# A DLRM tower on one core: two picked fields picked by halves of the batch, and new engine orders

**Profiler page.** One profiled execution on the slowest core, in us unless ns is written; L12 is line 12 of the kernel. 1 busy time (PEld: TensorE's weight loads), 2 busy tenths in 40 slices (PEclk: granted clock), 3 DMA queues, 4 the chain that ended last, 5 costly groups with the idle time before them and its releaser, 6 DMA issues.

```text
span 113.1 us, 3861 instructions
## 1 busy us (share of the span) xinstructions
PE 98.5 (87%) x1574; PEld 66.5 (59%) x1574; DVE 80.1 (71%) x254; ACT 58.1 (51%) x170; POOL 72.8 (64%) x79
## 2 busy tenths in 40 slices
PE   3899699999999999999674939989996798998992
PEld 3633254545555445444552638988784697884990
DVE  1396999999799999920069998963497769785021
ACT  4200405774403707711899997834598569483211
POOL 2777777877777787777767776777777777100000
PEclk9999999999999999999999999999999999999999
DMA  1899999999951112112212322122122112100000
GB/s 53 204 332 383 383 383 398 409 382 395 255 170 45 51 52 46 46 46 62 58 48 52 74 54 52 46 71 51 52 58 64 52 46 61 38 0 6 0 0 1
DMA packets 6802, 14.08 MB, mean 124 GB/s; under 512 B 3073, under 2 KB 4097, under 8 KB 6402
## 3 DMA queue, kind: packets, MB, share of 16 engines
q1 hardware_dynamic: 4482, 9.13, 23.0%
q0 software_dynamic: 2304, 4.72, 15.4%
HBM read 13.84 MB, written 0.00 MB: 122 GB/s over the span
## 4 chain that ended last, share of the span: by engine, by line
POOL 54%; issue 17%; PE 16%; DMA 5%; DVE 4%; POOLq 1%; ACT 1%
POOL rows L279 49%; POOL last_rows L285 5%; PE acc L787 5%; PE gram L770 5%; DMA last_rows<-joined,last_at 3%; PE top L801 2%; DVE pair_dots L395 2%; PE top L808 2%; DMA ids_sb<-in_ids_dram 2%; PE turned L739 1%; PE top L815 1%; POOLq L118 1%; DVE vecs L304 1%; ACT pair_dots L572 1%; DVE y_sb L415 1%
## 5 line engine op out<-in xcount | busy, mean ns | idle before, releaser
L279 POOL DMA_INDIRECT rows<-in_tbl_dram,ids_sb x54 | 55.1, 1020 | 17.5 <-issue 16.2
L395 DVE COPY_PREDICATED pair_dots<-over,gram 27x64 f32<-27x64 int32 (+2 forms) x128 | 27.0, 211 | 12.3 <-ACT pair_dots L572 10.2
L572 ACT ACTIVATE pair_dots<-gram 27x64 f32<-27x64 f32 (+1 forms) x128 | 26.6, 208 | 8.5 <-PE gram L770 3.5
L354 DVE TENSOR_SCALAR onehot<-wanted,row 128x512 bf16<-128x512 int16 x64 | 20.8, 384 | 3.6 <-ACT wanted L572 1.7
L572 ACT ACTIVATE vecs<-turned 128x512 f32<-128x512 f32 (+3 forms) x15 | 14.9, 1022 | 11.6 <-PE turned L730 11.5
L285 POOL DMA_INDIRECT last_rows<-joined,last_at x18 | 17.0, 943 | 5.5 <-issue 5.5
L572 ACT ACTIVATE vecs<-top 128x512 f32<-128x512 f32 x8 | 9.7, 1212 | 20.8 <-PE top L717 20.8
L703 PE MATMUL top<-onehot,table 128*128 128x512 bf16 x64 | 15.7, 379 | 1.6 <-DVE onehot L354 1.4
L787 PE MATMUL acc<-pair_dots,w_pair 128*128 128x128 f32 x128 | 15.6, 278 | 0.8 <-DVE pair_dots L395 0.8
L787 PEld LDWEIGHTS acc<-pair_dots,w_pair 128*128 128x128 f32 x128 | 14.7, 192 | 1.7 <-issue 1.7
L710 PE MATMUL top<-onehot,rest 128*128 128x512 bf16 x64 | 15.3, 379 | 0.1
(11 more groups left out here) (42 smaller groups left out, 71.7 us busy)
## 6 DMA issues: line engine op xcount, KB each, us to landing
table<-chunks SPq DMA_DIRECT2D x7, 512.0 KB, 10.4
pair_dots<-dense_rows SPq DMA_DIRECT2D x1, 1024.0 KB, 15.9
w_pair<-pair_weights SPq DMA_DIRECT2D x1, 1024.0 KB, 18.4
w_again<-dense_weights SPq DMA_DIRECT2D x1, 1024.0 KB, 21.3
wanted<-ids_by_field SPq DMA_DIRECT2D x1, 896.0 KB, 7.4
rows<-in_tbl_dram,ids_sb POOLq DMA_INDIRECT x54, 3.7
table<-chunks SPq DMA_DIRECT2D x4, 128.0 KB, 2.6
w_sb<-in_W_top_dram SPq DMA_DIRECT2D x1, 512.0 KB
```

Source lines behind the costliest of these rows:

```text
L279: pool.indirect_dma_start(out=rows[:, t, n, :], out_offset=None, in_=tables[f], in_offset=bass.IndirectOffsetOnAxis(ap=ids_sb[:, t, f:f + ...
L354: dve.tensor_scalar(chunk_rows(m, c), wanted[:, m, :], row[:, c:c + 1], None, ALU.is_equal).then_inc(onehot_made, 1)
L395: last = dve.copy_predicated(dot_cells(t, h, q, g, j, w - j), rows_over.to_broadcast([N, w - j, HALF]), gram_cells(t, h, q, RUN * g + j - ...
L572: return act.activation(dst, src, ACT.Copy)
```

**Starting point.**

- time, median of 3 runs: 114.23 us (113.75 to 115.56)
- the profiled execution, its own time: 114.91 us
- its span: 113.1 us
- PE busy: 98.5 us (87%)
- DVE busy: 80.1 us (71%)
- ACT busy: 58.1 us (51%)
- POOL busy: 72.8 us (64%)

**Task.**

```python
e = jnp.stack([tbl_f[ids[:, f]] for f in range(26)], axis=1)          # 512 x 26 x 128
combined = jnp.concatenate([dense[:, None, :], e], axis=1)            # 512 x 27 x 128
inter = jnp.einsum('bnd,bmd->bnm', combined, combined)[:, TRIU_I, TRIU_J]
h = jnp.concatenate([dense, inter, dense], axis=1)                    # 512 x 607
h = jnp.maximum(h @ W_top1 + b_top1, 0.0)                             # 607 -> 512
h = jnp.maximum(h @ W_top2 + b_top2, 0.0)                             # 512 -> 256
y = h @ W_top3                                                        # 256 -> 1
```

**Patch.** For fields 6 and 7 of the picked eight, TensorE's products and ScalarE's copy are done per half of the batch: tiles 0 and 1 first, tiles 2 and 3 as jobs of their own behind the first Gram of tile 0. The Grams of tiles 0 and 1 wait for eight of the now ten placements, those of tiles 2 and 3 for all. One-hot matrices and the parts of the tables are made as before. The lists of VectorE, ScalarE and TensorE are put in a new order, and the spare products in the middle of the kernel (4 + 1 + 7 + 3) are gone but for one in a new place; the four single ones ahead of tile 3's pair products stay.

```diff
+SPLIT = 2
+JOBS = len(FOUND) + SPLIT
+def job(m, h):
+    if h is None:
+        return m
+    return m + h * SPLIT
+def job_tiles(h):
+    return slice(0, 4) if h is None else slice(2 * h, 2 * h + 2)
...
-        def chunk_rows(m, c):
-            return onehot[:, m % 2, c * batch:(c + 1) * batch]
+        def chunk_rows(m, c, h=None):
+            if h is None:
+                return onehot[:, m % 2, c * batch:(c + 1) * batch]
+            return onehot[:, m % 2, c * batch + h * batch // 2:c * batch + (h + 1) * batch // 2]
+        def picked_columns(bank, h):
+            return bank[:, :] if h is None else bank[:, 0:batch // 2]
...
-            def place_picked(m):
-                act.wait_ge(rows_picked, m + 1)
-                copy(vecs[:, :, :, 1 + len(GATHERED) + m].rearrange("d t p -> d (t p)"), picked[m % 2][:, :]
+            def place_picked(m, h=None):
+                act.wait_ge(rows_picked, job(m, h) + 1)
+                copy(vecs[:, job_tiles(h), :, 1 + len(GATHERED) + m].rearrange("d t p -> d (t p)"), picked_columns(picked[m % 2], h)
...
-                if m >= 2 and first == 0:
-                    pe.wait_ge(picked_placed, m - 1)
+                if job(m, h) >= 2 and first == 0:
+                    pe.wait_ge(picked_placed, job(m, h) - 1)
...
-                    pe.wait_ge(picked_placed, len(FOUND))
+                    pe.wait_ge(picked_placed, len(FOUND) if t < tiles // 2 else JOBS)
```

TensorE's list from the sixth picked field to the first pair products (the last argument of a pick is now the half):

```diff
-            pick_high(6, 0, 8)
-            transposes(1, 1)
-            pick_rest(6, 0)
-            pick_rest(6, 1)
+            pick_high(6, 0, 8, 0)
+            pick_rest(6, 0, 0)
+            pick_rest(6, 1, 0)
+            pick_low(6, 0, 0)
+            pick_low(6, 1, 0)
+            pick_high(7, 0, 3, 0)
             transposes(1, 2)
-            pick_low(6, 0)
-            pick_low(6, 1)
-            pick_high(7, 0, 8)
+            pick_high(7, 3, 8, 0)
+            pick_rest(7, 0, 0)
+            pick_rest(7, 1, 0)
+            pick_low(7, 0, 0)
+            pick_low(7, 1, 0)
+            pick_high(6, 0, 5, 1)
             transposes(1, 3)
-            pick_rest(7, 0)
-            pick_rest(7, 1)
-            pick_low(7, 0)
-            pick_low(7, 1)
+            grams(0, 0)
+            pick_high(6, 5, 8, 1)
+            pick_rest(6, 0, 1)
+            pick_rest(6, 1, 1)
+            pick_low(6, 0, 1)
             transposes(1, 4)
-            grams(0, 0)
-            spare_products(acc[0], 4)
             grams(0, 1)
+            pick_low(6, 1, 1)
+            pick_high(7, 0, 8, 1)
+            grams(1, 0)
             transposes(2, 0)
-            spare_products(acc[0], 1)
-            grams(1, 0)
+            pick_rest(7, 0, 1)
+            pick_rest(7, 1, 1)
+            pick_low(7, 0, 1)
+            pick_low(7, 1, 1)
+            grams(1, 1)
             transposes(2, 1)
-            spare_products(acc[0], 7)
-            grams(1, 1)
-            transposes(2, 2)
             pair_products(0, 0)
             pair_products(0, 1)
...
             third_layer(0)
-            pair_products(1, 1)
+            second_layer_begun(1)
+            grams(2, 1)
             transposes_last(0)
-            grams(2, 1)
             transposes_last(1)
-            spare_products(top[1], 3)
+            second_layer_ended(1, 0)
+            second_layer_ended(1, 1)
             transposes_last(2)
-            second_layer_begun(1)
             transposes_last(3)
             grams_last(0)
```

VectorE's list at its end (`keep` copies a tile's results out of PSUM):

```diff
             lay_over(3, 1, 2)
+            lay_over(3, 1, 3)
             keep(2)
-            lay_over(3, 1, 3)
             first_layer(3)
             keep(3)
```

More of the change, by code:

```diff
@@ L431, in _ @@
             compare(1, 2)
+            take_rest(1, 0)
+            take_rest(1, 1)
             compare(1, 3)
@@ L435, in _ @@
             compare(1, 6)
-            take_rest(1, 0)
             compare(1, 7)
[L438 to L441, removed]
             compare(2, 0)
@@ L446, in _ @@
             compare(2, 4)
+            take_low(1, 0)
+            take_low(1, 1)
             compare(2, 5)
@@ L449, in _ @@
             compare(2, 7)
+            take_rest(2, 0)
+            take_rest(2, 1)
+            take_low(2, 0)
+            take_low(2, 1)
             compare(3, 0)
-            take_rest(2, 1)
             compare(3, 1)
-            take_low(2, 0)
-            take_rest(3, 0)
             compare(3, 2)
-            take_rest(3, 1)
-            take_low(2, 1)
             compare(3, 3)
@@ L460, in _ @@
             compare(3, 5)
+            take_rest(3, 0)
+            take_low(3, 0)
+            take_rest(3, 1)
+            take_low(3, 1)
             compare(3, 6)
             compare(3, 7)
-            take_low(3, 0)
-            take_low(3, 1)
             compare(4, 0)
@@ L468, in _ @@
             compare(4, 3)
-            take_rest(4, 0)
             compare(4, 4)
             compare(4, 5)
+            take_rest(4, 0)
+            take_rest(4, 1)
+            take_low(4, 0)
+            take_low(4, 1)
             compare(4, 6)
             compare(4, 7)
-            take_rest(4, 1)
             compare(5, 0)
-            take_low(4, 0)
-            take_low(4, 1)
-            place(dve, dve.tensor_copy, 0, 3)
             compare(5, 1)
-            take_rest(5, 0)
-            take_rest(5, 1)
-            take_low(5, 0)
             compare(5, 2)
-            take_low(5, 1)
             compare(5, 3)
@@ L489, in _ @@
             compare(5, 7)
+            take_rest(5, 0)
+            take_rest(5, 1)
+            take_low(5, 0)
+            take_low(5, 1)
+            take_rest(6, 0)
+            take_low(6, 0)
+            take_rest(6, 1)
+            take_low(6, 1)
             compare(6, 0)
@@ L513, in _ @@
             take_low(7, 1)
+            compare(7, 3)
+            compare(7, 4)
+            compare(7, 5)
             compare(7, 6)
             compare(7, 7)
+            find_last()
+            sum_weights(0)
             sum_weights(1)
@@ L522, in _ @@
             lay_over(0, 0, 3)
-            place(dve, dve.tensor_copy, 2, 0)
             lay_over(0, 1, 0)
@@ L526, in _ @@
             lay_over(0, 1, 2)
+            lay_over(0, 1, 3)
             lay_over(1, 0, 0)
-            lay_over(0, 1, 3)
+            place(dve, dve.tensor_copy, 2, 0)
             lay_over(1, 0, 1)
             lay_over(1, 0, 2)
+            lay_over(1, 1, 0)
             lay_over(1, 0, 3)
-            lay_over(1, 1, 0)
-            place(dve, dve.tensor_copy, 2, 2)
             lay_over(1, 1, 1)
             lay_over(1, 1, 2)
+            place(dve, dve.tensor_copy, 2, 2)
             lay_over(1, 1, 3)
             first_layer(0)
+            first_layer(1)
             place(dve, dve.tensor_copy, 2, 4)
@@ L549, in _ @@
             lay_over(2, 1, 3)
-            first_layer(1)
             lay_over(3, 0, 0)
             lay_over(3, 0, 1)
-            place_last(dve, dve.tensor_copy, 4)
+            place_last(dve, dve.tensor_copy, 5)
             lay_over(3, 0, 2)
             lay_over(3, 0, 3)
-            place_last(dve, dve.tensor_copy, 5)
+            keep(1)
             first_layer(2)
-            keep(1)
             place_last(dve, dve.tensor_copy, 7)
@@ L617, in _ @@
             place_picked(0)
-            place_picked(1)
             place_dense()
             place(act, copy, 0, 0)
+            place_picked(1)
             place(act, copy, 0, 1)
@@ L624, in _ @@
             place_picked(3)
+            place(act, copy, 0, 3)
+            place(act, copy, 0, 4)
             place(act, copy, 1, 0)
-            place(act, copy, 0, 4)
             place_picked(4)
@@ L629, in _ @@
             place_picked(5)
+            place_picked(6, 0)
             place(act, copy, 1, 2)
-            place_picked(6)
-            place_picked(7)
-            place(act, copy, 1, 4)
+            place_picked(7, 0)
             place(act, copy, 1, 3)
@@ L637, in _ @@
             lay_under(0, 0, 2)
+            place(act, copy, 1, 4)
             lay_under(0, 0, 3)
@@ L644, in _ @@
             lay_under(1, 0, 1)
-            place(act, copy, 2, 1)
             lay_under(1, 0, 2)
+            place_picked(6, 1)
             lay_under(1, 0, 3)
             lay_under(1, 1, 0)
+            place(act, copy, 2, 1)
+            place_picked(7, 1)
             lay_under(1, 1, 1)
@@ L652, in _ @@
             first_layer(0)
+            first_layer(1)
+            second_layer(0, 0)
             place(act, copy, 2, 3)
-            second_layer(0, 0)
             second_layer(0, 1)
-            first_layer(1)
             lay_under(2, 0, 0)
@@ L660, in _ @@
             lay_under(2, 0, 3)
+            lay_under(2, 1, 0)
             place_last(act, copy, 0)
-            lay_under(2, 1, 0)
             lay_under(2, 1, 1)
+            place_last(act, copy, 2)
             lay_under(2, 1, 2)
-            place_last(act, copy, 2)
             lay_under(2, 1, 3)
+            second_layer(1, 0)
+            second_layer(1, 1)
             lay_under(3, 0, 0)
```

(80 more changed lines are left out.)

9 lines of the change are left out of this document (removed).

**Estimate beforehand.** Bound by GpSimd's gathers and TensorE's backlog behind the first Gram; 2.2 us at the last transpose plus 0.5 behind it, less 0.5 for obstacles, gave 114.2 - 2.2 = 112.0 us, range 110.9 to 113.6.

**After the run.** The kernel now needs 3.8% more time.

The kernel after takes 118.53 us (median of 4 runs, 118.01 to 120.2) against 114.9 us for the kernel before on the same chip (113.75 the lowest); the ratio is 1.0383, 95% interval 1.0254 to 1.0512: slower by nearly 4%. Two of the after runs, the profiled one among them, took 118.0 us. The profiled execution took 118.04 us with a span of 116.2 us, 3.1 us more than before.

What follows compares the result with a forecast made beforehand.

Steps and rivals of the forecast that it cites:

- the first Gram about 5 us earlier: TensorE: 48 half products, 5.3 us, move behind the first Gram, which should start about 5 us before 54.52.
- half products at half the price: TensorE's picks of two fields: a half-width product was counted at 0.11 us, a whole one at 0.22 us.
- its named way to a slower kernel: Half products cost nearly as much as whole ones through weight loads; kernel ends at about 115 us; slower given chance 0.04.
- Tile 2's work is tied to its gathers: TensorE's tile 2 cannot move earlier, so of the 5 us only the backlog counts, 2.2 us saved at most.
- The sum: 2.2 us at the last transpose plus 0.5 us behind it, less 0.5 us for obstacles: 2.2 us saved.
- a backlog from the late first Gram: TensorE's work piled up from 54.52 us puts the last transpose at 100.42, 2.2 us behind its rows at 98.2.
- nothing in the change moves the gathers: GpSimd's indirect gathers: the last still starts at 95.6 us and its rows are there at about 98.2 us.
- dropping the spare products as free work regained: Moved half products fill stretches where TensorE waits or runs spare products, seven of which took 1.67 us.
- the end behind the last transposes 0.5 us shorter: Kernel's end: tile 2's third layer and VectorE copy no longer stand ahead of the last lay-over, some 0.5 us saved.
- its own bound: Whole kernel: at most 2.7 us saved, 2.2 us at the last transpose and 0.5 us behind it.

Runs made afterwards that it cites:

- the new front and the old tail: The kernel after up to tile 1's second Gram, from there all three lists as in the kernel before: 117.48 us against 114.54, ratio 1.0259.
- the old front and the new tail: The kernel before up to tile 1's second Gram and tile 1's lay-outs, then the three lists of after: 118.28 us against 114.54, ratio 1.0363.

**Why the prediction was wrong.**

The prediction was 112.0 us, faster by 2%; measured was 118.5, slower by 3.8% (ratio 1.0383, 1.0254 to 1.0512).

The main cause of the outcome is the new order of the lists behind tile 1's second Gram. Put alone into the kernel before, with whole picks, its 12 spare products ahead of that Gram and full clock in the profile, it made that kernel 3.6% slower (ratio 1.0363, 1.0262 to 1.0465). In it, `pair_products(1, 1)` (1.95 us) stands ahead of tile 2's last transposes, `transposes(2, 2)` behind tile 0's pair products, and `second_layer_begun(1)`, before which TensorE idles 0.51 us until VectorE's copy of a result and which takes 1.1 us, ahead of tile 2's second Gram. From tile 1's second Gram to tile 3's first the new order took 3.2 us more than the old one (25.1 against 21.9), and 3.3 us more when both had the new front (28.3 against 25.0). The chain of work that ended last shows the same: between 60 and 87 us it runs through the gathers in the kernel before, and through TensorE, VectorE and ScalarE with no gather in it once the new order stands there. Part of the 3.6% is not this order: in that run's profile 1.8 of 3.3 us came behind tile 1's second Gram, the rest with late gathers.

The second cause is what took back the gain of the front. With the new front and the old tail the kernel still took 2.6% longer than before (1.0259, 1.0183 to 1.0335): tile 3's first Gram came 1.7 us earlier, and then TensorE stopped for 2.41 us inside it and ran at half clock behind it. The two causes do not add up to the whole change's 3.8%. By the ratios the order is worth 3.6% behind the old front and 1.2% behind the new one, the front 2.6% or 0.2%. Their intervals overlap, so the times alone do not say which of the two is larger in the changed kernel; the 3.2 and 3.3 us of the profiles are what speaks for the order.

Point by point:

- It had the first Gram about 5 us earlier: right in kind, 3.9 us (50.64 against 54.52). It had half products at half the price: right, 0.11 us each, so its named way to a slower kernel, half products as dear as whole ones, is not what happened.
- "Tile 2's work is tied to its gathers", so that by the last gather TensorE is nearly up to date: this is the step that failed. The rows of tile 2 had all landed by 74.8 us, and their last transposes ran only at 79.35, in line behind 32 pair products and part of a second layer. The last gather of all started 1.2 us earlier than before and its rows waited about 7 us. The sum took 2.2 us off where 3.5 came on (last transposes at 103.95 against 100.42). The premise was off as well: the prediction took the late last transpose for a backlog from the late first Gram. In the profile before, TensorE waits 1.06 us for a gather of tile 3 at 87.01 us, so no backlog was left there, and an earlier first Gram had little to give; the lag behind the last gather arose in the last 13 us. The diff showed the new order; the prediction read it for what it moves forward and not for what it puts behind.
- It held that nothing in the change moves the gathers. They moved, to the good: the last one started at 93.8 to 94.4 us in all six kernels with the new front and at 95.4 to 97.2 in all five with the old list of VectorE there. Which step of that front does it was not tried.
- It counted dropping the spare products as free work regained. In the kernel before, dropping them alone brought one half-clock stretch of 3.4 us in the profile (up to four in other runs, by their mean clocks), and 0.5% (0.9992 to 1.0114). In the changed kernel's profile there were two. With 15 spare products put ahead of two of its Grams the clock was full in the profile and the kernel still 2.7% slower than before (1.0271, 1.0158 to 1.0384); in its profile the way from tile 3's first Gram to the last transposes fell from 12.9 to 10.5 us. The clock is a part, then, and not the main one.
- It did not foresee stops inside Grams. The kernel before has them too, 0.6 and 0.35 us of idle time inside Grams, off the chain of work that ended last, which runs through the gathers until 86.96 us. In the changed kernel they are 1.65 and 1.01 us and on that chain.
- It had the end behind the last transposes 0.5 us shorter with tile 2's copy moved: right, 12.3 against 12.7 us.
- Its range went down to 110.9 us, below the 114.2 - 2.7 = 111.5 that its own bound allowed.

From the profiles the 3.1 us split so: 2.2 us up to tile 3's first Gram, 1.3 us from there to the last transposes (stop and half clock about 2.4, less about 1.0, which I put down to second-layer work that had gone ahead), and 0.45 us back at the end.

Left open: what the new front is worth without stops, the size of the new order to better than a factor of three (1.2 to 3.6%), and how much of it lies in the lists of VectorE and ScalarE, which changed along with TensorE's. No kernel was run that is free of stops in its Grams.

**What to carry to other kernels.**

When a change starts a stage earlier, ask what the later stage really waits for. Here tile 2 was taken to be tied to its gathers, but their rows lay ready 4.5 us before TensorE came to them, since pair products stood ahead in its list. Work put ahead of what another engine waits for is free only where TensorE would really have waited. Follow each re-ordered list for what now stands in front of the next thing that another engine needs, and count a moved wait (here for a one-row copy on VectorE) as work. Undoing one step of a new order may show nothing when the next step holds the same place; crossing the first and the second half of the lists told more.

**What the runs showed of the hardware.**

TensorE stops at fixed places of its own instruction count. In four profiles (the kernels before and after, and after with 15 spare products or with 42 small products put in) the unexplained stops inside dense work lay 256 records apart or at multiples of it (961, 1217, 1473, 1729, 2498, 2753, give or take one), in the other seven profiles within 8 records of such a place, and the 42 small products, inserted early, moved the program against them, not them. One Gram of 64 samples is 256 records and takes 1.8 us; an instruction packet of 16 KB took 1.15 us, and TensorE went on 2.6 us after its start (63.55 to 66.16), at all 26 such stops 2.3 to 2.7 us after. So Grams with little between them run out of instructions, for 0.35 to 2.48 us. What makes a packet start early or late was not found. The Trainium skill (Runtime: NRT & Kernel Launch, Instruction fetch mechanics) states blocks of 16 KiB or 256 instructions and calls the cost of crossing one mostly hidden; this case agrees on the block and differs on the cost, and the measured stops decide.

The granted clock fell to 0.50 for 3.4 us at a time (in two profiles once for 6.8), in the changed kernel after windows in which TensorE was busy for 2.42 and 1.85 of 4 us, and 32 pair products took 5.18 us instead of 3.74. In the run with the 42 small products it fell as well without a stop in the Gram ahead, behind a wait of 1.67 us. Such a window does not always bring it down: with the old front and the new tail TensorE was busy for 2.31 and 1.55 of 4 us in the same windows, and the clock stayed full. The same kernel before, on one chip, took from 113.6 to 116.3 us, so single profiles differ by more than 1% with the same program.
